# Expert rows gathered into the output accumulators, tokens added to the shared outputs by VectorE

## What was changed

The shared blocks (0 to 15) are evicted by VectorE instead of ScalarE: ScalarE's queue loads the block's tokens into the `y_store` buffer ahead of time (`load_tokens`), VectorE adds the `down` bank to them in place (`add_tokens`), and ScalarE's queue stores the sum (`store_shared`). So `shared_y` holds token plus shared output. In the attention stage `acc` is loaded from `shared_y` instead of from the tokens, the `moe` buffers with their loads and their 16 additions on VectorE are gone, and GpSimd's gathers add straight into `acc`, two tiles at the end of each of units 2 to 25, of the sequence whose output was added a unit earlier. The first output addition of a unit waits for the gathers of its sequence that were issued up to then. Declarations of semaphores are left out of the diff.

```diff
@@ -244,12 +244,10 @@
...
         sum_b = tile(ctx, "sum_b", [P, 2, H2], side="right")
         rot_raw = sum_b[:].rearrange("p h t -> p (h t)")
-        NM = 5
-        moe = tile(ctx, "moe", [P, NM, D], side="right")
 
...
              "rope_in", "angles_in", "raw_in0", "raw_in1", "wr_in",
              "divisor_sent0", "divisor_sent1", "rot_swapped0", "rot_swapped1", "out_sent")
...
@@ -258,7 +256,7 @@
...
              "picked_made", "counted", "share_made", "padding_made", "placed", "first_known", "tables_made",
...
         sems("cap_filled", "cap_made", "unit_made", "unit_rounded", "proj_done", "ckv_high", "proj_taken", "kr_done",
              "lat_turned", "lat_high", "lat_low", "head_done", "head_high", "head_low", "wr_high", "wr_low",
...
@@ -443,21 +441,14 @@
...
                 head_weights(1, h)
             sp.wait_ge(on["y_done"], NBK)
+            for n in range(2):
+                sp.wait_ge(on[f"y_sent{n}"], 16 * (NT // 2))
             for u, (p, b) in enumerate(units):
                 if u + 1 < NU:
...
                 if u < NB:
                     for t in range(u * TB, (u + 1) * TB):
-                        sp.dma_start(acc[:, t, :], x_t[:, t, :]).then_inc(on[f"x_back{u}"], 16)
-                if u == 1:
-                    for n in range(2):
-                        sp.wait_ge(on[f"y_sent{n}"], 16 * (NBK // 2))
-                for t in (2 * (u // 3), 2 * (u // 3) + 1) if u % 3 == 1 and u // 3 < NT // 2 else ():
-                    if t >= NM:
-                        sp.wait_ge(on["moe_added"], t - NM + 1)
-                    else:
-                        sp.wait_ge(on["y_done"], NBK)
-                    sp.dma_start(moe[:, t % NM, :], shared_y[t]).then_inc(on[f"base_in{t % NM}"], 16)
+                        sp.dma_start(acc[:, t, :], shared_y[t]).then_inc(on[f"shared_back{u}"], 16)
                 if u and units[u - 1][0] == PAIRS - 1:
                     for tt in range(TB):
...
@@ -585,14 +576,9 @@
...
             def gather(t, j):
 
-                s = t % NM
-                if j == 0:
-                    pool.wait_ge(on[f"base_in{s}"], 16 * (t // NM + 1))
-                else:
-                    pool.wait_ge(on[f"part_in{s}"], 16 * (TOP_K * (t // NM) + j))
-                pool.indirect_dma_start(moe[:, s, :], None, sorted_y,
+                pool.indirect_dma_start(acc[:, t, :], None, sorted_y,
                                         bass.IndirectOffsetOnAxis(ap=place[:, t, j:j + 1], axis=0),
-                                        compute_op=ALU.add).then_inc(on[f"part_in{s}"], 16)
+                                        compute_op=ALU.add).then_inc(on[f"part_in{t // TB}"], 16)
 
             sine(0)
...
@@ -621,10 +607,13 @@
...
                 pool.tensor_tensor(sum_b_lo, sum_b[:], sum_b_hi.bitcast(F32), ALU.subtract).then_inc(
                     on["sums_low"], 1)
-                n, j = divmod(u - 2, TOP_K)
-                if 0 <= n < NT // 2:
-                    gather(2 * n, j)
-                    gather(2 * n + 1, j)
+                if u >= 2 and u - 2 < NT // 2 * TOP_K:
+                    n, b = divmod(u - 2, NB)
+                    pool.wait_ge(on["out_added"], TB * (u - 1))
+                    if n:
+                        pool.wait_ge(on[f"part_in{b}"], 32 * n)
+                    gather(b * TB + n // TOP_K * 2, n % TOP_K)
+                    gather(b * TB + n // TOP_K * 2 + 1, n % TOP_K)
 
         def scalar_program(act):
...
@@ -682,18 +671,23 @@
...
             def evict(b):
                 act.wait_ge(on["y_done"], b + 1)
+                act.wait_ge(on[f"y_sent{b % 2}"], 16 * (b // 2))
+                r = b - NT
+                act.wait_ge(on["scale_made"], r + 1)
+                act.activation(y_store[:, b % 2, :], banks[3], ACT.Copy, scale=row_scale[:, r % 4:r % 4 + 1]
+                               ).then_inc(on["y_evicted"], 1)
+                act.wait_ge(on["y_evicted"], b + 1)
+                act.dma_start(sorted_y[r * P:(r + 1) * P, :], y_store[:, b % 2, :]).then_inc(on[f"y_sent{b % 2}"], 16)
+
+            def load_tokens(b):
+
                 if b >= 2:
                     act.wait_ge(on[f"y_sent{b % 2}"], 16 * (b // 2))
-                if b < NT:
-                    act.activation(y_store[:, b % 2, :], banks[3], ACT.Copy).then_inc(on["y_evicted"], 1)
-                else:
-                    r = b - NT
-                    act.wait_ge(on["scale_made"], r + 1)
-                    act.activation(y_store[:, b % 2, :], banks[3], ACT.Copy, scale=row_scale[:, r % 4:r % 4 + 1]
-                                   ).then_inc(on["y_evicted"], 1)
+                act.dma_start(y_store[:, b % 2, :], x_t[:, b, :]).then_inc(on[f"token_in{b % 2}"], 16)
+
+            def store_shared(b):
                 act.wait_ge(on["y_evicted"], b + 1)
-                dst = shared_y[b] if b < NT else sorted_y[(b - NT) * P:(b - NT + 1) * P, :]
-                act.dma_start(dst, y_store[:, b % 2, :]).then_inc(on[f"y_sent{b % 2}"], 16)
+                act.dma_start(shared_y[b], y_store[:, b % 2, :]).then_inc(on[f"y_sent{b % 2}"], 16)
 
             def copy_logits(g):
...
@@ -720,14 +714,15 @@
...
                 act.wait_ge(on["up_done"], NT)
                 act.activation(w_cat_hi[:], cat_raw[:], ACT.Copy).then_inc(on["cat_high"], 1)
-                evict(NT - 2)
+                store_shared(NT - 2)
+                load_tokens(NT - 1)
                 project(0)
                 hid_high(NT - 1)
...
                 project(2)
                 turn(1)
-                evict(NT - 1)
+                store_shared(NT - 1)
                 for t in range(3, NT):
                     project(t)
...
@@ -798,7 +793,10 @@
...
                 if b == NT:
                     projections()
-                if b >= 2 and b not in (NT, NT + 1):
+                if b == 1:
+                    load_tokens(0)
+                    load_tokens(1)
+                if b >= NT + 2:
                     evict(b - 2)
                 silu(b)
...
@@ -814,6 +812,10 @@
...
                     split_high(8, slot1)
                     split_high(9, slot1)
+                if 2 <= b < NT:
+                    store_shared(b - 2)
+                    if b > 2:
+                        load_tokens(b - 1)
                 if b < 2:
                     for t in range(8 + 4 * b, 10 + 4 * b):
...
@@ -970,6 +972,12 @@
...
                                   hid_t[:, b % 2, 0].bitcast(F32), ALU.subtract).then_inc(on["hid_low"], 1)
 
+            def add_tokens(b):
+                dve.wait_ge(on["y_done"], b + 1)
+                dve.wait_ge(on[f"token_in{b % 2}"], 16 * (b // 2 + 1))
+                dve.tensor_tensor(y_store[:, b % 2, :], banks[3], y_store[:, b % 2, :], ALU.add).then_inc(
+                    on["y_evicted"], 1)
+
             def project(t):
                 bank, i, j = banks[6 + t % 2], t % 2, t % TB
...
@@ -997,12 +1005,15 @@
...
                 dve.tensor_tensor(w_cat_lo[:], cat_raw[:], w_cat_hi[:].bitcast(F32), ALU.subtract).then_inc(
                     on["cat_low"], 1)
+                add_tokens(NT - 2)
                 dve.wait_ge(on["angles_in"], 32)
                 project(0)
...
                     project(t)
                     turn(t - 1)
+                    if t == 2:
+                        add_tokens(NT - 1)
                     if t == NT - 2:
                         scale(0)
...
@@ -1263,6 +1274,8 @@
...
                 elif b:
                     hid_low(b - 1)
+                if 2 <= b < NT:
+                    add_tokens(b - 2)
                 if b == NBK - 1:
                     dve.wait_ge(on["rope_in"], 32)
...
@@ -1329,9 +1342,9 @@
...
                 dve.wait_ge(on["out_done"], TB * u + tt + 1)
                 if p == 0 and tt == 0:
-                    dve.wait_ge(on[f"x_back{b}"], 16 * TB)
-                if tt == 0 and u >= 5:
-                    dve.wait_ge(on["moe_added"], min(2 * ((u - 2) // 3), NT))
+                    dve.wait_ge(on[f"shared_back{b}"], 16 * TB)
+                if p and tt == 0:
+                    dve.wait_ge(on[f"part_in{b}"], 32 * min(p, TB // 2 * TOP_K))
                 if p:
                     dve.wait_ge(on["out_added"], TB * (u - NB) + tt + 1)
...
@@ -1377,13 +1390,6 @@
...
                 if u + 1 < NU:
                     rotate_low(u + 1)
-                n = (u - 5) // 3
-                for t in (2 * n, 2 * n + 1) if u % 3 == 2 and 0 <= n < NT // 2 else ():
-                    dve.wait_ge(on[f"x_back{t // TB}"], 16 * TB)
-                    dve.wait_ge(on[f"part_in{t % NM}"], 16 * TOP_K * (t // NM + 1))
-                    dve.wait_ge(on["out_added"], TB * u)
-                    dve.tensor_tensor(acc[:, t, :], moe[:, t % NM, :], acc[:, t, :], ALU.add).then_inc(
-                        on["moe_added"], 1)
                 if b == 1 and p + 1 < PAIRS:
                     rotary_weights(p + 1)
                 for n in range(2):

```

(6 more changed lines are left out.)

## The computation

```python
xn = layernorm(x)
# mixture of experts: one shared expert, and 3 of 7 routed ones for each token
output = _expert_ffn(xn, Ws1, Wsg, Ws2)            # silu(x @ w1) * (x @ wg) @ w2
for e in range(7):
    w_e = jnp.sum(topk_probas * (topk_idxs == e), axis=-1)
    output = output + _expert_ffn(xn, W1[e], Wg[e], W2[e]) * w_e[..., None]
# latent attention with rotary parts, 16 heads, causal, scores clipped at +-80
attn_out = attention(xn) @ W_O.T
return x + attn_out + output
```

## Where the time went without the edit

| | |
|---|---|
| time before, median of 3 runs | 1313.83 us (1313.67 to 1315.88) |
| the profiled execution's own time | 1315.45 us |
| its span | 1313.7 us |
| TensorE matmul busy | 1283.4 us (98%) |
| VectorE busy | 721.2 us (55%) |
| ScalarE busy | 654.0 us (50%) |
| GpSimd busy | 624.0 us (48%) |
| DMA traffic | 123.34 MB, mean 94 GB/s |

### Its profile

The page is one execution under the profiler, slowest core; times in us unless marked ns, Lnnn a source line. Parts: engine busy times, 40 slices in busy tenths (PEclk is TensorE's granted clock), DMA queues, the critical chain, the costliest instruction groups (busy, mean ns, idle before and its releaser), DMA issues.

```text
span 1313.7 us, 20572 instructions
## 1 busy us (share of the span) xinstructions
PE 1283.4 (98%) x6233; PEld 1048.0 (80%) x6233; DVE 721.2 (55%) x1349; ACT 654.0 (50%) x1179; POOL 624.0 (48%) x535
## 2 busy tenths in 40 slices
PE   4999999999999999999999999999999999999998
PEld 3788888888888888888887787787887878777886
DVE  6371155323222222222225787887888888788886
ACT  6421233222222222222225777777777777777785
POOL 5125584995060004200002477667766776676543
PEclk9999999999999999999999999999999999999999
DMA  8225553665151213312113243433243323322012
GB/s 275 63 77 221 195 188 98 185 191 147 58 158 52 65 58 105 112 50 65 58 41 116 71 95 71 79 48 81 40 95 60 62 64 65 79 45 60 17 49 97
DMA packets 82168, 123.34 MB, mean 94 GB/s; under 512 B 20177, under 2 KB 28497, under 8 KB 82065
## 3 DMA queue, kind: packets, MB, share of 16 engines
q1 hardware_dynamic: 51216, 60.62, 16.4%
q0 software_dynamic: 11312, 27.23, 9.5%
q10 hardware_dynamic: 19536, 34.17, 7.9%
HBM read 74.41 MB, written 39.05 MB: 86 GB/s over the span
## 4 chain that ended last, share of the span: by engine, by line
PE 81%; POOL 7%; DVE 3%; DMA 3%; issue 3%; ACT 2%; SPq 2%; ACTq 0%; DVEq 0%; POOLq 0%
PE bank L49 74%; PE bank L1479 2%; DMA rot_sin<-sum_b 2%; PE bank L1421 2%; POOL sum_b L615 1%; POOL sum_b L612 1%; POOL rot_sin L579 1%; POOL rot L584 1%; SPq L432 1%; POOL sum_b L617 1%; PE bank L1564 1%; DVE store_b L1225 1%; ACT store_b L758 1%; DMA rows_b<-in_x 1%; SPq L433 1%
## 5 line engine op out<-in xcount | busy, mean ns | idle before, releaser
L49 PE MATMUL bank<-store_b,store_a 128*128 128x512 f32 (+1 forms) x1536 | 321.3, 361 | 4.4 <-DVE store_b L1310 2.3
L49 PE MATMUL bank<-slots,x_turned 128*128 x1296 | 317.5, 394 | 0.3 <-DVE x_turned L948 0.3
L49 PEld LDWEIGHTS bank<-store_b,store_a 128*128 128x128 f32 x1536 | 256.9, 189 | 62.5 <-issue 9.2
L49 PEld LDWEIGHTS bank<-slots,x_turned 128*128 128x128 f32 x1296 | 239.2, 188 | 48.2 <-issue 0.7
L970 DVE TENSOR_TENSOR hid_t<-bank,hid_t 128x512 fp32r<-128x512 f32 x70 | 48.4, 691 | 343.9 <-ACT hid_t L680 343.9
L49 PE MATMUL bank<-slots,hid_t 128*128 (+1 forms) x840 | 208.4, 397 | 0.0
L49 PE MATMUL bank<-store_b 128*128 128x512 f32 x768 | 180.0, 389 | 2.4 <-ACT bank L859 2.3
L49 PEld LDWEIGHTS bank<-slots,hid_t 128*128 128x128 f32 x840 | 153.7, 188 | 30.8
L49 PEld LDWEIGHTS bank<-store_b 128*128 128x128 f32 x768 | 143.9, 188 | 33.4 <-issue 3.4
L1310 DVE TENSOR_TENSOR store_b<-p_store,store_b 128x512 fp32r<-128x512 f32 x128 | 131.9, 1033 | 32.1 <-ACT store_b L848 31.9
L551 POOL CAST slots<-staging 128x512 f32 (+1 forms) x84 | 51.8, 617 | 187.6 <-PE bank L49 171.6
(11 more groups left out here) (201 smaller groups left out, 1755.4 us busy)
## 6 DMA issues: line engine op xcount, KB each, us to landing
staging<-in_w SPq DMA_DIRECT2D x56, 256.0 KB, 2.8
sorted_y<-y_store ACTq DMA_DIRECT2D x54, 256.0 KB
rows<-sorted_x ACTq DMA_DIRECT2D x51, 260.0 KB, 2.7
rot_sin<-sum_b SPq DMA_DIRECT2D x128, 64.0 KB, 2.0
staging<-in_wg SPq DMA_DIRECT2D x28, 256.0 KB, 2.8
shared_y<-y_store ACTq DMA_DIRECT2D x16, 256.0 KB
raw<-in_wot SPq DMA_DIRECT2D x16, 256.0 KB, 2.8
acc<-in_x SPq DMA_DIRECT2D x16, 256.0 KB, 3.5
```

What stands on the lines that cost most here:

```text
L49: made = pe.matmul(out, a, b, start=first and n == 0, stop=last and n == len(pairs) - 1, skip_group_check=onto)
```

## Measured

About level: a run takes 0.13% less time than it did.

| | before | after |
|---|---|---|
| time, median of 20 runs each | 1315.16 us | 1313.53 us |
| ratio, with its 95% interval | | 0.9987 (0.9981 to 0.9992) |
| span of the profiled execution | 1313.7 us | 1312.3 us |
| TensorE matmul busy | 1283.4 us | 1281.5 us |
| VectorE busy | 721.2 us | 726.1 us |

The account below looks back on a forecast made before the run. The prediction took TensorE to bound the kernel where the change acts. It summed 1313.8 - 2.2 to about 1311.6 us, counting 0 to 0.5 us for the new evictions, with a range of 1309.3 to 1314.8 us.

Parts of the forecast that it names:

- Both terms: Attention units: TensorE waits removed, 2.2 us won; shared blocks: 16 evictions with an addition on VectorE, 0 to 0.5 us added.
- at most 3.5 us can be won in that stage: Attention stage: TensorE busy 501.50 of 505.00 us over 27 units, so at most 3.5 us can be won.
- The term of 2.2 us: Attention units: three TensorE waits for GpSimd's partial sums, in stretches beginning with a pair of additions, go; 2.2 us won.
- 0 to 0.5 us: Shared blocks: VectorE's 16 evictions with addition queue behind `down`'s subtraction and hide under the `gated` product; 0 to 0.5 us.
- The strongest other side: All 16 shared blocks: held ScalarE and longer VectorE delay TensorE, 11 us less 2.2, about 1322.7 us; slower by over 0.2%: 0.13.
- the output additions never waited for gathers: Attention units: outputs that wait for GpSimd's gathers come about two units later, some 37 us, so that wait should be met.
- the 2.3 us that TensorE waits for a rescaling near the end: Near the end, after the last gather: TensorE's 2.3 us wait for a rescaling stays.
- the start of the sum: Whole kernel: the time before the change from which the forecast subtracts its gain, 1313.8 us.

## Review

### Why the prediction was right in the sum and wrong in its terms

The forecast was -2.2 us by the attention units, 0 to +0.5 us by the shared blocks, and 1311.6 us in sum. Measured were 1313.53 us and a ratio of 0.9987, that is -1.6 us. Both terms were too small, 2.2 for a gain of about 5 us and at most 0.5 for a loss of about 2 us; that the time still fell into the range of 1309.3 to 1314.8 us is luck, as the two errors largely cancel. Below, gains and losses in us are by the measured ratios, and a unit runs from ScalarE's eviction of one unit's divisor rows to its next; unit times and waits are from one profiled execution of each kernel.

- **Main cause: the 16 additions of 0.69 us that VectorE no longer makes between the attention units.** The prediction named it, and the start of its path: later clips and exponentials. It took GpSimd's partial sums to wait for the exponentials, which they did once, for 0.5 us. The link it did not name is the eviction of the next unit's rotary rows, which stands behind the first exponentials in ScalarE's queue: DMAs swap the halves of these rows, GpSimd's multiplication of them waited for these DMAs 30 times, 68.3 us in all, and the sums stand behind that multiplication. Without the additions this eviction came 0.81 to 1.26 us earlier in each of the eight units that followed one. With those additions alone cut from 512 to 8 columns in the kernel before, and every load, gather and wait kept, the time fell to 0.9971 of the time before (0.9959 to 0.9983), 3.8 us; with the whole attention part and the old evictions it fell to 0.9966 (0.9954 to 0.9978), 4.5 us. The eight units fell from 153.18 us in sum to 149.03 with the additions cut and to 147.35 with the whole change; half of the difference between these two (0.85 us) lies in one unit, where the swapped rows landed late.
- **The step that failed in the sum: "at most 3.5 us can be won in that stage", because TensorE was busy 501.5 of 505 us.** The units won 5.2 us, between profiles. Busy time is no floor here: the same 2744 matmuls at the same clock showed 571.02 us busy before and 568.78 us after. The term of 2.2 us came from three visible idle times of TensorE (0.57, 1.21, 0.44 us), and the largest was not the additions' alone: there the swapped rows took 6.01 us from the eviction to GpSimd, where 4.6 are usual. A reading that finds the whole was open in the old trace: the eight units after additions are together some 6 us longer than the mean of the units from 8 to 27 of the same sequence that follow none (unit 9 took 19.80 us, units 13, 17 and 25 of its sequence 18.12 to 18.16), though five of the eight show no idle time of TensorE over 0.2 us.
- **The other step that failed: "0 to 0.5 us" for the new evictions.** In the shared blocks they cost nothing, as said: after the first 14 evictions TensorE was within 0.02 us of the kernel before. But the last evictions, of blocks 13 to 15, reach into the latent projections, where the next work has no long product to hide under, and that stretch was not read. There the first routed product came 2.2 us late. With the new evictions, token loads and stores alone in the kernel before it was 1.7 us slower (ratio 1.0013, 1.0003 to 1.0022). About half of the loss is ScalarE standing twice, 2.27 and 2.12 us, behind a store that waits for VectorE, before roundings and copies that TensorE needs: with two of the stores moved behind such work and one token load moved ahead of a store, the attention stage's first output addition came 1.2 us earlier, and the whole change reached 0.9969 of the time before (0.9958 to 0.9980) instead of 0.9987. The other half stays open.
- **The strongest other side**, 11 us by ScalarE and VectorE in all 16 shared blocks, had the mechanism (ScalarE held in its queue until VectorE has added) but not the place: it bites at the blocks next to the projections, not in every one.
- **The two together:** alone, the parts gave 4.5 us of gain and 1.7 us of loss, 2.8 us in sum, where the whole gave 1.6. The intervals allow the difference of 1.2 us; its cause is not shown.
- **What held:** the output additions never waited for gathers; the 2.3 us that TensorE waits for a rescaling near the end stayed (2.31 us in both profiles); the DMA moved the same 123.34 MB.
- **The level:** 1.3 us of the 1.9 us between 1311.6 and 1313.53 us is the start of the sum, 1313.83 us as the median of three runs, where 20 runs gave 1315.16 us.

At the projections some VectorE operations are drawn out beside GpSimd's, in both kernels. In the whole change an addition of two SBUF tiles started on VectorE at 200.65 us and took 1.42 us, where the median of its 16 is 0.31 us:

```profile
200.65 1.42 DVE L994 TENSOR_TENSOR kr<-kr_cos,kr_sin 128x128 f32<-128x128 f32 x1
```

On GpSimd, a subtraction of two SBUF tiles had started 0.01 us earlier; it ended at 201.93, VectorE's addition at 202.07 us:

```profile
200.64 1.29 POOL L544 TENSOR_TENSOR slots<-staging,slots 128x512 fp32r<-128x512 f32 x1
```

The Trainium skill, page "SBUF — State Buffer", section "SBUF: two separate sides", says that a VectorE operation with two SBUF inputs and a GpSimd operation that reads SBUF exclude each other for the whole instruction; these two rows agree, the later one ending 0.14 us after the earlier. TensorE's next transposition came at 202.17 us, after a wait of 0.71 us. The kernel before has such rows too (1.08 us at 184.59 and 1.21 us at 186.83 us, with a wait of TensorE of 0.37 us at 185.78), so how much of the loss is theirs is not shown.

### What to carry to other kernels

Where an engine is 98% busy, price what is moved off another engine by the length of the loop's rounds with it and without it, like with like, and not by the busy engine's idle time, which here showed 2.2 of some 5 us. When an eviction is handed from one engine to another, look at every place where the old engine's queue must still wait for the new one to finish, above all where the stages meet: here a store that waited held all that stood behind it in ScalarE's queue for 2.27 and 2.12 us. And when two terms of a change have opposite signs, run each alone; the whole showed a gain of 1.6 us where the parts, alone, showed a gain of 4.5 and a loss of 1.7 us. Last, follow a chain through every queue it passes: the sums that TensorE waited for stood behind a product that waited for DMAs, and not, as it seemed, for the exponentials that they add.

### What the hardware showed that was not expected

Before the last 12 matmuls TensorE stands idle for 2.3 us in every profile (2.26 to 2.31). In the profiles of the kernel before and of the change's attention part alone they then ran at the full granted clock and took about 3.0 us; in the other six profiles of this change and its parts they took 4.27 to 4.58 us. The windows of the kernel after, from the last unit's divisor rows on (stretch, length, busy, granted clock, DMA share, GB/s), show the lower of the two levels, 1.2 GHz, in the second row for most of its length:

```profile
1299.46:1305.46 6.00, 3.69 (x16) 0.99 0.04 6
1305.46:1309.46 4.00, 3.60 (x9) 0.59 0.34 131
```

and those of the kernel before the upper, 2.4 GHz:

```profile
1302.35:1308.35 6.00, 3.69 (x16) 1.00 0.14 45
1308.35:1312.35 4.00, 2.05 (x9) 1.00 0.59 223
```

Here the same idle time led to either level, and 1.3 to 1.6 us of a difference between two single executions can be this alone. Of the 20 executions of the kernel after, the eight whose mean granted clock was 1.000 took 1312.7 us on average, the twelve at 0.997 to 0.999 took 1313.9 us.
